# Grouped attention with 32-row score tiles and one softmax for sixteen heads

### What does this kernel compute?

```python
# H=16 query heads, Hkv=4 key/value heads, D=64
q = apply_rope(heads(x @ Wq, 16)); k = apply_rope(heads(x @ Wk, 4)); v = heads(x @ Wv, 4)
k = repeat(k, 4); v = repeat(v, 4)                 # four query heads share one key head
att = einsum('bhtd,bhsd->bhts', q, k) / sqrt(64)
att = softmax(where(tril, att, -inf))
y = einsum('bhts,bhsd->bhtd', att, v)
h = h + merge(y) @ Wo
```

### What was edited?

Each key head's 32 rotary pairs stay on their own 32 partitions and are used from there: a product has 32 rows and 113 columns, and the four key heads write to four banks. One maximum, one subtraction and one sum cover all sixteen heads; GpSimd multiplies the probabilities by the inverse sums ahead of the transposes. Values are the loaded operand, so the outputs come out transposed, two heads on each half of the partitions. Projections, values and output share two banks (`px`). Eight residual buffers replace four, and their rows go in two transfers (`copy_rows`).

```diff
-    keys = [m.sb(f"keys{b}", [P, 2, QUAD, KV, T]) for b in (0, 1)]
+    turned_k = [m.sb(f"turned_k{b}", [P, 2, QUAD, T]) for b in (0, 1)]
+    pr = [m.sb(f"pr{b}", [P, KV, REP, T]) for b in range(4)]
+    psc = m.ps("psc", [P, KV, 512])
+    px = m.ps("px", [P, 2, 512])
...
+    CORE, EXP, TURN, OUT, END = 5, 6, 7, 8, 9
+    scored = psc[0:T, :, 0:C].rearrange("p g (r t) -> p g r t", r=REP)
...
+        def normal(s, t):                                   # GpSimd
+            pool.wait_ge(d_rec, s + 1)
+            tile = pr[t % 4][0:T, :, :, :].rearrange("p g r t -> p (g r) t")
+            pool.tensor_tensor(tile, tile, rec[0:T, :].unsqueeze(2).to_broadcast([T, KV * REP, T]), ALU.mult)
...
-        in_steps(act, [(CORE, values), (CORE, weigh(0)), (LATE, turned(3)), (2, place_keys), (CORE, weigh(1)), (CORE, turned(0)),
-                       (CORE, weigh(2)), (CORE, turned(1)), (LATE, out_turned(0)),
-                       (CORE, weigh(3)), (CORE, turned(2)), (LATE, out_turned(1))], N, LEAD, UNROLL)
+        in_steps(act, [(TURN, turned(0)), (EXP, weigh(0)), (TURN, turned(1)), (EXP, weigh(1)),
+                       (TURN, turned(2)), (TURN, outs(0)), (TURN, turned(3)), (EXP, values), (TURN, outs(1))],
+                 N, LEAD, UNROLL)
...
+        def shift(s, t):                                    # VectorE
+            dve.wait_ge(t_sc, s + 1)
+            dve.tensor_reduce(top[0:T, :, :], scored, AX_X, ALU.max).then_inc(d_mx, 1)
+            dve.wait_ge(d_mx, s + 1)
+            wait(dve, t_tr, (s - 3) * 4)
+            dve.tensor_tensor(pr[t % 4][0:T, :, :, :], scored, top[0:T, :, :].unsqueeze(3).to_broadcast([T, KV, REP, T]),
+                              ALU.subtract).then_inc(d_sh, 1)
+        def inverse(s, t):
+            dve.wait_ge(a_ex, s * 2 + 2)
+            dve.tensor_reduce(tot[0:T, :], pr[t % 4][0:T, :, :, :].rearrange("p g r t -> p (g r) t"), AX_X, ALU.add)
...
+            dve.reciprocal(rec[0:T, :], tot[0:T, :]).then_inc(d_rec, 1)
...
+        in_steps(dve, [(END, residual), (0, rope_keys), (EXP, inverse), (0, rope_queries), (CORE, shift)],
+                 N, LEAD, UNROLL)
...
+        def bank_free(p):                                   # TensorE, ahead of each projection
+            wait(pe, a_v, p - EXP)
+            wait(pe, d_h, p - OUT)
...
+                    wait(pe, d_sh, s)
+                    for g in range(KV):
+                        pe.matmul(psc[0:T, g, 0:C], idb[0:T, 0:T], mask[0:T, :, :].rearrange("p r t -> p (r t)"),
+                                  start=True, stop=False)
+                for r in (2 * half, 2 * half + 1):
+                    for a in (0, 1):
+                        for g in range(KV):
+                            rows = slice(FR * g, FR * g + FR)
+                            ins = pe.matmul(psc[0:T, g, r * T:(r + 1) * T], turned_q[b][rows, r, a, x, :],
+                                            turned_k[b][rows, a, x, :], start=False, stop=(r == REP - 1 and a == 1))
...
+                for g in (2 * x, 2 * x + 1):
+                    ins = pe.matmul(po[DH * (g % 2):DH * (g % 2) + DH, 0:C], v[t % 2][0:T, g, :], prt[0:T, g, :],
+                                    start=True, stop=True)
...
-        in_steps(pe, [(CORE, project_values), (0, project_keys),
-                      (CORE, scores(0)), (LATE, turn_weights(3)), (LATE, weighted(2)), (OUT, output),
-                      (CORE, scores(1)), (CORE, turn_weights(0)), (LATE, weighted(3)),
-                      (0, project_queries),
-                      (CORE, scores(2)), (CORE, turn_weights(1)), (CORE, weighted(0)), (LATE, turn_out(0)),
-                      (CORE, scores(3)), (CORE, turn_weights(2)), (CORE, weighted(1)), (LATE, turn_out(1))],
+        in_steps(pe, [(0, project_keys), (TURN, turn_weights(0)), (CORE, scores(0)), (TURN, turn_weights(1)),
+                      (0, project_queries), (TURN, weighted(0)), (TURN, turn_weights(2)), (CORE, scores(1)),
+                      (TURN, turn_weights(3)), (OUT, output), (EXP, project_values), (TURN, weighted(1))],
                  N, LEAD, UNROLL)
```

More of the change, by code:

```diff
@@ L1276, in grouped_attention @@
 def grouped_attention(nc, m, ctx, io, idf, xnt, h_in, h_out):
+    N, LEAD, UNROLL = SAMPLES, 16, 8
     wq = m.sb("wq", [P, KD, REP, 2, P])
@@ L1279, in grouped_attention @@
     wv = m.sb("wv", [P, KD, KV * DH])
-    wo = m.sb("wo", [P, HEADS // 2, D])
+    wo = m.sb("wo", [P, 2, REP, D])
     cos = m.sb("cos", [P, T])
@@ L1283, in grouped_attention @@
     idb = m.sb("idb", [P, P], BF16)
-    mask = m.sb("mask", [P, KV, T], BF16)
+    mask = m.sb("mask", [P, REP, T], BF16)
     turned_q = [m.sb(f"turned_q{b}", [P, REP, 2, QUAD, T]) for b in (0, 1)]
-    keys = [m.sb(f"keys{b}", [P, 2, QUAD, KV, T]) for b in (0, 1)]
+    turned_k = [m.sb(f"turned_k{b}", [P, 2, QUAD, T]) for b in (0, 1)]
     qm = [m.sb(f"qm{b}", [P, 4, QUAD, T]) for b in (0, 1)]
     km = m.sb("km", [P, 4, QUAD, T])
-    turned_k = m.sb("turned_k", [P, 2, QUAD, T])
     xcur = [m.sb(f"xcur{b}", [P, KD, T]) for b in (0, 1)]
[L1291 to L1302, removed]
+    v = [m.sb(f"v{b}", [P, KV, DH]) for b in (0, 1)]
+    pr = [m.sb(f"pr{b}", [P, KV, REP, T]) for b in range(4)]
+    prt = m.sb("prt", [P, KV, C])
+    ot = [m.sb(f"ot{b}", [P, 2, REP, T]) for b in (0, 1)]
+    top = m.sb("top", [P, KV, REP])
+    tot = m.sb("tot", [P, KV * REP])
+    rec = m.sb("rec", [P, KV * REP])
+    h = [m.sb(f"h{b}", [P, D]) for b in range(UNROLL)]
+    psc = m.ps("psc", [P, KV, 512])
+    px = m.ps("px", [P, 2, 512])
     ptr = m.ps("ptr", [P, 512])
     po = m.ps("po", [P, 512])
-    pot = m.ps("pot", [P, 512])
-    pout = m.ps("pout", [P, 512])
     weights = m.sem("weights")
@@ L1312, in grouped_attention @@
     g_k = m.sem("g_k")
-    a_k = m.sem("a_k")
     t_q = m.sem("t_q")
@@ L1323, in grouped_attention @@
     a_ex = m.sem("a_ex")
+    d_tot = m.sem("d_tot")
+    d_rec = m.sem("d_rec")
+    g_pn = m.sem("g_pn")
     t_tr = m.sem("t_tr")
@@ L1326, in grouped_attention @@
     t_o = m.sem("t_o")
-    d_rec = m.sem("d_rec")
-    d_o = m.sem("d_o")
-    t_ot = m.sem("t_ot")
     a_ot = m.sem("a_ot")
@@ L1332, in grouped_attention, with turned_by @@
     d_h = m.sem("d_h")
[L1333 to L1336, removed]
+    loaded = [m.sem(f"loaded{b}") for b in range(UNROLL)]
+    stored = [m.sem(f"stored{b}") for b in range(UNROLL)]
+    CORE, EXP, TURN, OUT, END = 5, 6, 7, 8, 9
     block = ctx.enter_context(nc.Block())
+    scored = psc[0:T, :, 0:C].rearrange("p g (r t) -> p g r t", r=REP)
     def per_quad(p, t):
         return (p - t % QUAD) // QUAD
+    def turned_by(p):
+        return min(p + 1, N) if isinstance(p, int) else p + 1
     @block.sync
@@ L1345, in _ @@
         for tile, name in ((wq[:].rearrange("p k r a c -> p k (r a c)"), "gwq"),
-                           (wk[:].rearrange("p k a c -> p k (a c)"), "gwk"), (wv[:], "gwv"), (wo[:], "gwo")):
+                           (wk[:].rearrange("p k a c -> p k (a c)"), "gwk"), (wv[:], "gwv")):
             sp.dma_start(tile, io[name].rearrange("(k p) n -> p k n", p=P)).then_inc(weights, 16)
+        rows = io["gwo"].rearrange("(x g r d) n -> x g d r n", x=2, g=2, r=REP)
+        for x in (0, 1):
+            for g in (0, 1):
+                sp.dma_start(wo[DH * g:DH * g + DH, x, :, :], rows[x, g]).then_inc(weights, 16)
         sp.dma_start(cos[:], io["cos"]).then_inc(weights, 16)
@@ L1351, in load @@
         def load(s, t):
[L1352 to L1357, removed]
+            wait(sp, stored[t], 32 * (s // UNROLL) if isinstance(s, int) else (s - t) * 4)
+            copy_rows(sp, h[t], h_in[bass.ds(s, 1), :, :].rearrange("s t d -> (s t) d"), loaded[t])
         def store(s, t):
             sp.wait_ge(d_h, s + 1)
[L1361 to L1366, removed]
+            copy_rows(sp, h_out[bass.ds(s, 1), :, :].rearrange("s t d -> (s t) d"), h[t], stored[t])
+        in_steps(sp, [(END, store), (CORE, load)], N, LEAD, UNROLL)
+        for t in range(UNROLL):
+            sp.wait_ge(stored[t], 32 * (N // UNROLL))
     @block.gpsimd
     def _(pool):
-        for b in (0, 1):
-            pool.memset(v[b][:, :, DH:], 1.0).then_inc(g_made, 1)
-            pool.memset(keys[b][:].rearrange("p a s g t -> p (a s g t)"), 0.0).then_inc(g_made, 1)
         pool.memset(idb[:], 0.0).then_inc(g_made, 1)
         pool.memset(mask[:], 0.0).then_inc(g_made, 1)
-        pool.wait_ge(g_made, 6)
+        pool.wait_ge(g_made, 2)
         pool.affine_select(out=idb[:], in_=idb[:], compare_op=ALU.not_equal, fill=1.0, base=0,
@@ L1379, in _ @@
         pool.affine_select(out=mask[:], in_=mask[:], compare_op=ALU.is_ge, fill=-1e30, base=0,
-                           pattern=[[0, KV], [-1, T]], channel_multiplier=1).then_inc(g_made, 1)
+                           pattern=[[0, REP], [-1, T]], channel_multiplier=1).then_inc(g_made, 1)
         def rotate_keys(p, t):
@@ L1385, in rotate_keys @@
             wait(pool, d_km, per_quad(p, t) + 1)
```

(153 more changed lines are left out.)

### What does the profiler show before the change?

The page is one execution under the profiler, slowest core; times in us unless marked ns, Lnnn a source line. Parts: engine busy times, 40 slices in busy tenths (PEclk is TensorE's granted clock), DMA queues, the critical chain, the costliest instruction groups (busy, mean ns, idle before and its releaser), DMA issues. The chain is left out here.

```text
span 5161.7 us, 58408 instructions
## 1 busy us (share of the span) xinstructions
PE 4100.0 (79%) x16778; PEld 2558.9 (50%) x16778; DVE 3145.4 (61%) x4775; ACT 1934.1 (37%) x3851; POOL 2159.8 (42%) x1669
## 2 busy tenths in 40 slices
PE   5777777877788777677777599999999997169891
PEld 2333333333333333266666366666666676136561
DVE  3998998899898998946665544444444444200012
ACT  4555555555555555413333132232323231011110
POOL 4676666667666766612222311111111101361225
PEclk8898888889888988958889699999999996579895
DMA  1000000000000000020111200000000004353565
GB/s 60 13 20 20 20 20 19 20 19 20 20 20 20 20 11 8 8 89 26 31 29 32 83 10 12 12 12 12 12 12 12 12 13 153 105 178 127 146 169 130
DMA packets 162534, 225.92 MB, mean 44 GB/s; under 512 B 13376, under 2 KB 141056, under 8 KB 162016
## 3 DMA queue, kind: packets, MB, share of 16 engines
q1 hardware_dynamic: 144192, 170.01, 10.8%
q0 software_dynamic: 14592, 40.98, 3.1%
q10 hardware_dynamic: 3488, 11.97, 0.6%
HBM read 144.92 MB, written 77.99 MB: 43 GB/s over the span
## 5 line engine op out<-in xcount | busy, mean ns | idle before, releaser
L324 POOL TENSOR_TENSOR m_dbu<-m_du,m_bs 128x904 f32<-128x904 f32 x512 | 1071.7, 2102 | 471.2 <-DVE m_hs L520 470.9
L520 DVE TENSOR_TENSOR_SCAN m_hs<-m_da,m_dbu 128x904 f32<-128x904 f32 x512 | 1042.2, 2035 | 58.3 <-ACT m_da L455 34.2
L639 PE MATMUL m_py<-m_hs,idf 128*128 128x452 f32 x2048 | 1000.9, 616 | 1.2 <-DVE m_hs L529 1.2
L455 ACT ACTIVATE m_da<-m_delta,m_nega 128x448 f32<-128x448 f32 x1024 | 605.8, 628 | 317.5 <-DVE m_hs L520 306.5
L529 DVE TENSOR_TENSOR m_hs<-m_hs,m_pc 128x904 f32<-128x904 f32 x512 | 560.8, 1095 | 55.4 <-PE m_pc L630 40.1
L639 PEld LDWEIGHTS m_py<-m_hs,idf 128*128 128x128 f32 x2048 | 440.7, 216 | 270.6 <-issue 252.0
L630 PE MATMUL m_pc<-m_bc,m_sel 96*128 96x452 bf16 x512 | 202.0, 394 | 373.8 <-DVE m_hs L529 373.8
L1430 ACT ACTIVATE ga_pr<-ga_sh 113x452 f32<-113x452 f32 x256 | 148.4, 580 | 924.4 <-DVE ga_sh L1484 924.3
L1395 POOL TENSOR_TENSOR ga_turned_q<-ga_qm 128x452 f32<-128x452 f32 x64 | 73.1, 1142 | 943.0 <-DVE ga_qm L1463 756.5
L1481 DVE TENSOR_REDUCE ga_top<-ga_psc 113x4 f32<-113x452 f32 x256 | 160.2, 626 | 481.8 <-PE ga_psc L1556 481.8
L1554 PE MATMUL ga_psc<-ga_keys,ga_turned_q 128*113 128x452 f32 x1024 | 436.5, 549 | 20.1 <-DVE ga_sh L1484 20.1
(11 more groups left out here) (262 smaller groups left out, 7051.1 us busy)
## 6 DMA issues: line engine op xcount, KB each, us to landing
ex_wi<-in_ewi SPq DMA_DIRECT2D x16, 1024.0 KB, 5.2
ex_wo<-in_ewo SPq DMA_DIRECT2D x16, 1024.0 KB, 7.9
m_patches<-in_patches SPq DMA_DIRECT2D x16, 768.0 KB, 5.8
places<-en_zero ACTq DMA_DIRECT2D x16, 512.0 KB, 3.2
ex_tok<-places SPq DMA_DIRECT2D x16, 512.0 KB, 9.0
answers<-ex_ans SPq DMA_DIRECT2D x16, 512.0 KB, 9.9
ga_h<-h SPq DMA_DIRECT2D x64, 113.0 KB
h<-ga_h SPq DMA_DIRECT2D x64, 113.0 KB
```

What stands on the lines that cost most here:

```text
L324: pool.tensor_tensor(dbu[i % 4][:], du[b][:, 2 * jp:2 * jp + 2].rearrange("p j s t -> p j (s t)"), bs[:, n, :].unsqueeze(1).to_broadcast([ ...
L455: ins = act.activation(da[i % 2][:, j * C:(j + 1) * C].rearrange("p (s t) -> p s t", s=QUAD)[:, :, 1:T], delta[b][:, 2 * jp + j, :, 1:T], ...
L520: dve.tensor_tensor_scan(cell[:].rearrange("p j c -> p (j c)"), da[i % 2][:, 0:2 * C], dbu[i % 4][:].rearrange("p j c -> p (j c)"), 0.0, A ...
L639: ins = pe.matmul(py[:, j, 0:C], idf[:, :], hs[i % 4][:, j, :], start=(n == 0), stop=(n == NS - 1))
```

### How fast was the old version?

| what | before |
|---|---|
| median time (3 runs) | 5162.68 us (5156.32 to 5172.38) |
| profiled execution: time / span | 5163.32 us / 5161.7 us |
| TensorE busy, share of span | 4100.0 us, 79% |
| VectorE busy, share of span | 3145.4 us, 61% |
| ScalarE busy, share of span | 1934.1 us, 37% |
| GpSimd busy, share of span | 2159.8 us, 42% |
| mean granted TensorE clock | 0.881 |
| first and last output matmul of the stage (`ga_pout`) | 2992.2 and 4298.2 us |

### What was expected?

The prediction took TensorE to bound the changed stage. Savings of 2.1 + 0.8 + 0.9 = 3.8 us a sample, 245 us over 64 samples, were to give 4910 us, range 4810 to 5040.

### Did it help?

The kernel now needs 7.1% less time.

The changed kernel takes 4798.26 us (median of 4 runs, 4794.37 to 4803.45) against 5167.4 us for the kernel before on the same chip: the ratio is 0.9289, 95% interval 0.9269 to 0.9309. That is 369 us less. The forecast was 4910 us with a range of 4810 to 5040, so the time lies just under the range.

The account below looks back on a forecast made before the run.

Parts of the forecast that it names:

- Where the bound lies: Grouped attention stage: TensorE bounds it, busy 390.71 of 400 us at clock 1.00, 21.3 us a sample; VectorE about half busy.
- the long softmax on VectorE: Maximum and subtraction, about 2.2 us each, between samples' scores; over 5 us of TensorE work fills that time, little new waiting.
- The removed transposes: Grouped attention on TensorE: the eight transposes of the outputs go, saving 0.9 us a sample.
- The term of the scores: Scores on TensorE: 64 passes at 0.06 us, 4.0 us a sample instead of 6.1, saving 2.1 us.
- The three savings: TensorE, a sample: scores 2.1, values 0.8 and output transposes 0.9 us, together 3.8 us, 245 us in all.
- The term of the values: Values on TensorE: 8 passes of 0.38 us, half overlapped 2.3 us a sample instead of 3.2, saving 0.8 us.
- The way to slower: Scores: 64 small passes each expose a 0.18 us load, over 11 us a sample, kernel near 5430 us; chance of slower 0.04.

### Why was the prediction too slow?

**The main cause is that products on different parts of the array run at once.** The change cuts the scores into products of 32 rows for four row groups, and the values into products of 64 columns for two halves. A float32 product is two passes, one record each. With the same products in an order that takes the row groups one after the other and puts other work between the two halves, the kernel takes 5095 us instead of 4798. Against the kernel before, which took 5167 us beside the first and 5154 us beside the second, the gain falls from 369 to 59 us, so 310 us of it hang on the order. The order of the scores alone (4982 us) accounts for 197 us and that of the values alone (4908 us) for 122 us.

**Where the bound lies was right.** I argued that TensorE bounds the stage and that the long softmax on VectorE hides behind output, values and transposes. TensorE was busy 390.71 of 400 us before and 399.98 after, at a granted clock of 1.00 in both, and it waited for VectorE's subtraction only 7.8 us in the whole stage, none of it in the middle. VectorE works 9.3 us a sample, near the 10 that I expected. The removed transposes have no line after, as forecast; by starts they had cost 0.8 us a sample, not 0.9.

**The term of the scores was mis-sized, and it made the miss.** I expected 64 passes at 0.06 us, 4.0 us a sample, a saving of 2.1 us. They take 2.0 us, a saving of 4.1 us. The 2 us of difference over 64 samples are 128 us; the forecast of 4910 us was 112 us too high. (The three savings add up to 245 us, which taken from 5163 us gives 4918 and not 4910; the 8 us have no reason in the prediction.) Two steps led to the 0.06 us:

- I read a row of routed attention, 8 passes in 0.65 us, as 0.08 us for each, and took it for incomplete overlap. Such a merged row runs to the modelled end of its last pass, and a pass is shown for about 0.26 us. A stretch of 0.1 us touches seven of them, which means that one starts every 0.05 us: two groups, one pass of each per 0.1 us, so the overlap was complete already.
- I held that a float32 product's two passes on the same rows block the passes behind them, so that at most half overlaps, with any number of groups. In the changed kernel the passes start in waves of four, one wave every 0.099 us. Passes on the same rows do go one after the other, 0.099 us apart, but in this order they do not hold up the other groups. With neighbours from one, two and four row groups 32 passes take 2.44, 1.47 and 0.99 us: each further group helped.

The Trainium skill, in "TensorE: Matmul & The Clock Gate", Part 3 on packing small matmuls, states 3.07 times for four tiles of 32 rows with 512 columns. This trace comes near it: 64 passes of 113 columns 0.099 us apart would be 6.3 us, and they took 2.0, 3.2 times less. The same part says that matmuls start and end strictly in order, without reordering. That does not fit the kernel that takes the row groups one after the other. With passes on the same rows 0.099 us apart, four groups of eight in strict order would need at least 2.8 us from the first start to the last, and 2.26 us were measured (3505.007 to 3507.266 us), so here passes on other rows started ahead of their turn.

**The term of the values was a little small.** I expected 2.3 us a sample against 3.2 before; by starts it is 1.8 against 3.0, 1.2 us saved instead of 0.8. The halves overlap fully: two value products next to each other took 0.91 us, and one alone, with other work put between them, 0.90 us. Without that overlap the exchange would have lost time: four products at 0.90 us are 3.6 us, more than the 3.0 us before.

**Two smaller terms were left out and nearly cancel.** The gaps of TensorE, 9.3 us in 400 before, about 0.5 us a sample, are gone. Four transposes of the weights, which now stand beside products of other shapes, take 0.52 us on average instead of 0.39, about 0.5 us a sample over four groups.

**The way to slower did not happen.** It was that each small pass would expose its own load of 0.18 us, so that scores take over 11 us; the loads run beside the passes, ten of them touched in each 0.1 us while fourteen passes are.

### What carries over to other kernels?

Where products use only a part of the array's rows or columns, put those on different parts next to each other in the order of issue: here the order of three loops alone took the kernel from 4982 to 4798 us, and the place of two products from 4908 to 4798 us. Read the pace of such products from the start of one row to the start of the next, or from counts in short stretches, never from the length of a merged row. Then check that another engine does not become the bound; here VectorE had room, at 244 of 400 us.

### What did the hardware show that was not expected?

- A product that loads 64 columns and streams 452 takes 0.90 us alone; another on the other half of the columns beside it adds 0.01 us.
- Even with eight neighbours on the same rows, 32 passes took 2.44 us rather than 3.2. The next group began right behind the fifth pass of the one ahead, 0.49 us after that one's start, with three of its passes still to come.
- Products on 32 rows between products of full height cost about 0.2 us more than their passes: 32 passes, four to 0.1 us, would be through in 0.8 us, and the next product starts 0.99 us after the first. Half of this, 0.09 us, lies between the first wave and the second, the rest ahead of the next product. The Trainium skill, "TensorEngine Tiling (Array Packing)", under Key Properties, says that changing the tiling mode drains the engine. The pause at the end agrees with that, though no run here isolates it. The pause behind the first wave need not come from it: when the row groups go one after the other, the first pass of the second group is also 0.19 us ahead of what reads as its second (3505.499 and 3505.692 us), with no change of height.
